# A graph network's second layer: five of 25 tiles summed by gathers that add in SBUF, the rest by matrix product

### What does this kernel compute?

```python
def _L1_gnn_ref(x, src, dst, W_conv, b_conv, W1, b1, W2, b2):
    ...
    h = x * jax.lax.rsqrt(out_deg)[:, None]
    h = h @ W_conv
    m = jax.ops.segment_sum(h[src], dst, num_segments=N, indices_are_sorted=True)
    h = m * jax.lax.rsqrt(in_deg)[:, None] + b_conv
    h = jax.nn.relu(h)
    h = jax.nn.relu(h @ W1.T + b1)
    return h @ W2.T + b2
...
x = _layernorm(x + _L0_gnn_ref(...))
x = _layernorm(x + _L1_gnn_ref(x, src, dst, ...))
x = _layernorm(x + _L2_gnn_ref(...))
x = _layernorm(x + _L3_gnn_ref(...))
```

### What does the change do?

The first group (the five tiles of lowest degree) leaves the matrix product. The stage before stores `h1` to DRAM as well, with a row of zeros for empty slots. In the second layer POOL, after its 25 gathers of x1, gathers for each of the five tiles one source row per slot into `few_sum`; every slot after the first is added to what lies in SBUF by the DMA (`compute_op=ALU.add`). The number of slots is 1 + 2 x `few_slots`, where `few_slots` is half of the highest degree in the fifth tile, rounded down. TensorE transposes the five sums into the bank that the rest of the layer reads. The groups are now finished in the order 1, 2, 0, 3, 4; the work between the blocks of group 3 is that of both group 2 and group 0, placed closer together. ACT's and VectorE's loops over groups are written out.

```diff
+    h1_dram = dram("h1_dram", (NP + 1, HID1), F32)
...
+                s(nc.vector.tensor_scalar(few_slots, ki[:, GT - 1:GT], 1, None, ALU.arith_shift_right))
...
+                    if g == 0:
+                        s(nc.vector.tensor_copy(few_src[:, :, :], work[:, at, :]))
...
+                    hold(sp, h1_ready, g * GT + (GT + 1))
+                    sp.dma_start(h1_rows[ds(g, 1), :, :, :].rearrange("o p t d -> p (o t) d"),
+                                 h1[:, ds(g * (GT * HID1), GT * HID1)].rearrange("p (t d) -> p t d", t=GT)).then_inc(h1_out, 16)
                 sp.wait_ge(x_in2, 16)
                 sp.wait_ge(x1_out, 16 * NG)
+                sp.wait_ge(h1_out, 16 * NG)
...
-                load_blocks(sp, wt3, block3_in, block_used)
+                load_blocks(sp, wt3, block3_in, block_used, 1, NG - 1)
...
+                few = pool.value_load(few_slots, min_val=1, max_val=(K - 1) // 2)
+
+                def stage_slot(k, half):
+                    nc.gpsimd.tensor_copy(few_stage[:, half, :], few_src[:, :, ds(k, 1)].rearrange("p t o -> p (t o)")
+                                          ).then_inc(few_staged, 1)
+
+                stage_slot(0, 0)
+                pool.wait_ge(few_staged, 1)
+                for i in range(GT):
+                    gather(few_sum[:, i, :], h1_dram, few_stage[:, 0, i:i + 1]).then_inc(few_land[i], 16)
+                stage_slot(1, 1)
+                with pool.Fori(0, few) as it:
+                    for half in range(2):
+                        hold(pool, few_staged, it * 2 + (half + 2))
+                        for i in range(GT):
+                            hold(pool, few_land[i], it * 32 + (16 * half + 16))
+                            gather(few_sum[:, i, :], h1_dram, few_stage[:, 1 - half, i:i + 1], compute_op=ALU.add
+                                   ).then_inc(few_land[i], 16)
+                        stage_slot(bounded(pool, it * 2 + (half + 2), 2, K - 1), half)
+                for i in range(GT):
+                    hold(pool, few_land[i], pool.snap(few * 32 + 16, min_val=48, max_val=1 << 20))
+                pool.sem_inc(few_ready, 1)
...
-                for t in range(NT):
-                    pool.wait_ge(p_ready, t + 2)
-                    scatter(p2_dram, node_of_rank[:, t, 0:1], big_a[:, t * D:(t + 1) * D]).then_inc(p_out, 16)
+                for s in range(NG):
+                    for i in range(GT):
+                        t = turn_of[s] * GT + i
+                        pool.wait_ge(p_ready, s * GT + i + 2)
+                        scatter(p2_dram, node_of_rank[:, t, 0:1], big_a[:, t * D:(t + 1) * D]).then_inc(p_out, 16)
...
+                def turn_few(g):
+                    scales(g)
+                    pe.wait_ge(scale_ready, g + 1)
+                    pe.wait_ge(few_ready, 1)
+                    for i in range(GT):
+                        last = nc.tensor.transpose(five[:, i * P:(i + 1) * P], few_sum[:, i, :], ident[:, :])
+                    last.then_inc(few_psum, 1)
...
+                spread, tight = (1, 3, 11, 12, 13, 15, 17, 19, 21), (1, 2, 6, 7, 8, 9, 10, 11, 12)
+                between = [[], steps_of(0, spread), steps_of(1, tight) + [(13, turn_few, 2)]
+                           + steps_of(2, (14, 15, 19, 20, 21, 22, 22, 23, 24)), steps_of(3, spread)]
                 pe.wait_ge(ones_set, 1)
-                for g in range(NG):
-
-                    pe.wait_ge(sum_read, g + 1)
+                for n, g in enumerate((1, 2, 3, 4)):
+
+                    pe.wait_ge(sum_read, 1 if g == 1 else place_of[g - 1] + 2)
                     for b in range(NT):
-                        if g > 0 and b in between:
-                            between[b](g - 1)
-                        pe.wait_ge(block3_in[b % WR], g * (16 * NT // WR) + 16 * (b // WR + 1))
+                        for at, one, s in between[n]:
+                            if at == b:
+                                one(s)
+                        pe.wait_ge(block3_in[b % WR], n * (16 * NT // WR) + 16 * (b // WR + 1))
...
-                with dve.Fori(0, NG) as g:
+                for g in range(NG):
+                    mine = turn_of[g]
...
+                    if mine > 0:
+                        dve.wait_ge(block_used, (mine - 1) * NT + (NT + WR))
+
+                        nc.vector.tensor_tensor(hmt[:, :].rearrange("p (h n) -> p h n", h=2), halves,
+                                                row.rearrange("p (h n) -> p h n", h=2), ALU.mult).then_inc(sum_read, 1)
+                    else:
+                        dve.wait_ge(few_psum, 1)
+                        nc.vector.tensor_tensor(hmt[:, :], five, row, ALU.mult).then_inc(sum_read, 1)
```

More of the change, by code:

```diff
@@ L124, in build @@
         deg_rank = sb("deg_rank", [P, NT])
-        plan = sb("plan", [1, 5 * NT + NG + 2], I32)
+        plan = sb("plan", [1, 5 * NT + NG + 2 + 1], I32)
         need, offs, windows = plan[:, 0:NT], plan[:, NT:2 * NT], plan[:, 2 * NT:3 * NT]
@@ L128, in build @@
         pna_rings, pna_quads = plan[:, 3 * NT + NG + 1:3 * NT + NG + 2], plan[:, 3 * NT + NG + 2:4 * NT + NG + 2]
-        pna_offs = plan[:, 4 * NT + NG + 2:]
+        pna_offs = plan[:, 4 * NT + NG + 2:5 * NT + NG + 2]
+        few_slots = plan[:, 5 * NT + NG + 2:]
         slot_k = sb("slot_k", [P, K])
+        few_src = sb("few_src", [P, GT, K], I32)
         tab_edge = sb("tab_edge", [P, NT, K, 2], I32)
@@ L191, in deviation, with gather @@
             nc.scalar.activation(dev[:, :], mv[:, :, 1], ACT.Sqrt, bias=eps[:, :]).then_inc(std_ready, 1)
-        def gather(to, table, index):
-            return nc.gpsimd.indirect_dma_start(to, None, table, IndirectOffsetOnAxis(ap=index, axis=0))
+        def gather(to, table, index, **how):
+            return nc.gpsimd.indirect_dma_start(to, None, table, IndirectOffsetOnAxis(ap=index, axis=0), **how)
         def scatter(table, index, rows, **how):
@@ L295, in _ @@
                 sp.dma_start(p2_dram[NP:NP + 1, :], lowrow[:, :]).then_inc(pads_out, 16)
+                sp.dma_start(h1_dram[NP:NP + 1, :], zeros[0:1, 0:HID1]).then_inc(pads_out, 16)
                 sp.wait_ge(pair_ready, 2)
@@ L308, in _ @@
                     sp.dma_start(rows[t], zeros[:, :]).then_inc(zero_out[t // ZG], 16)
-                sp.wait_ge(pads_out, 32)
+                sp.wait_ge(pads_out, 48)
                 sp.wait_ge(edges_out, 16)
@@ L662, in _ @@
                 s(nc.vector.tensor_scalar(tmp_i, tmp_i, 1, HALF, ALU.max, ALU.min))
+                s(nc.vector.tensor_scalar(few_slots, few_slots, 1, None, ALU.max))
                 s(nc.vector.tensor_scalar(windows, windows, 1, None, ALU.max))
@@ L829, in build @@
             "w_in2", "x_in2", "hid_psum", "hid_ready", "out_psum", "y_ready", "step2", "stored"))
-        x1_ready, x1_out, t_psum, t_ready, h_psum, h1_ready = (sem(n) for n in (
-            "x1_ready", "x1_out", "t_psum", "t_ready", "h_psum", "h1_ready"))
+        x1_ready, x1_out, t_psum, t_ready, h_psum, h1_ready, h1_out = (sem(n) for n in (
+            "x1_ready", "x1_out", "t_psum", "t_ready", "h_psum", "h1_ready", "h1_out"))
         var2, dev2 = sem("var2"), sem("dev2")
@@ L846, in _ @@
                 x1_rows = x1_dram.rearrange("(g t p) d -> g p t d", t=GT, p=P)
+                h1_rows = h1_dram[0:NP, :].rearrange("(g t p) d -> g p t d", t=GT, p=P)
                 sp.sem_inc(stored, 1)
@@ L986, in build @@
         x2t = psb3("x2t", [P, 2, GTP])
+        few_sum = psb3("few_sum", [P, GT, HID1])
+        few_stage = psb3("few_stage", [P, 2, GT], I32)
         block3_in = [sem(f"block3_in{i}") for i in range(WR)]
@@ L994, in build, with load_blocks @@
         var4, dev4 = sem("var4"), sem("dev4")
+        few_land = [sem(f"few_land{i}") for i in range(GT)]
+        few_staged, few_ready, few_psum = sem("few_staged"), sem("few_ready"), sem("few_psum")
         STEP4 = 7
+        turn_of = [1, 2, 0, 3, 4]
+        place_of = {g: s for s, g in enumerate(turn_of)}
         halves = banks[:, 0:2, 0:HGT]
-        def load_blocks(sp, ring, landed, used_sem):
+        def load_blocks(sp, ring, landed, used_sem, first, groups):
             by_group = dense[0:NP * NP, :].rearrange("(g i s p n) two -> g s p i (n two)", g=NG, i=GT, s=NT, p=P)
-            with sp.Fori(0, NG) as g:
+            with sp.Fori(0, groups) as g:
                 with sp.Fori(0, NT // WR) as q:
@@ L1006, in load_blocks @@
                         sp.dma_start(ring[:, j, :, :].rearrange("p (i n) two -> p i (n two)", i=GT),
-                                     by_group[ds(g, 1), ds(q * WR + j, 1), :, :, :].rearrange("a b p i n -> (a b p) i n")
+                                     by_group[ds(g + first, 1), ds(q * WR + j, 1), :, :, :].rearrange("a b p i n -> (a b p) i n")
                                      ).then_inc(landed[j], 16)
             for j in range(WR):
-                sp.wait_ge(landed[j], 16 * NT)
+                sp.wait_ge(landed[j], 16 * groups * (NT // WR))
```

(59 more changed lines are left out.)

### What does the profiler show before the change?

How to read it: one execution, slowest core, us unless ns; L and a number is a source line. 1 busy time by engine, 2 the same in 40 slices (tenths; PEclk the granted TensorE clock), 3 DMA queues, 4 the chain that set the end, 5 groups by cost and what they waited for, 6 DMA issues and landing times. The chain is left out here.

```text
span 2622.2 us, 40761 instructions
## 1 busy us (share of the span) xinstructions
PE 1877.3 (72%) x9488; PEld 1399.3 (53%) x9488; DVE 1445.1 (55%) x2454; ACT 537.6 (21%) x898; POOL 1210.8 (46%) x1333
## 2 busy tenths in 40 slices
PE   4000000899975548768997499999999999599997
PEld 4000000666653337635554478788888888366664
DVE  7768888777753323202322598888888786111111
ACT  0500000222211112201111234334444444000000
POOL 5374878767667710040001575555666666100000
PEclk9999999999997769879998799999999999799998
DMA  5888720677743240099993432222222233388884
GB/s 208 350 292 297 266 63 1 181 217 215 216 125 120 81 120 20 30 306 319 312 318 116 119 105 71 81 79 84 81 86 85 87 90 96 124 273 274 264 268 161
DMA packets 312597, 432.75 MB, mean 165 GB/s; under 512 B 33177, under 2 KB 284261, under 8 KB 305746
## 3 DMA queue, kind: packets, MB, share of 16 engines
q1 hardware_dynamic: 265618, 346.00, 40.2%
q0 software_dynamic: 46912, 85.94, 11.3%
HBM read 334.90 MB, written 97.01 MB: 165 GB/s over the span
## 5 line engine op out<-in xcount | busy, mean ns | idle before, releaser
L194 POOL DMA_INDIRECT big_a<-p_dram,pna_stage x480 | 456.2, 951 | 281.5 <-DVE banks L1455 150.8
L197 POOL DMA_INDIRECT dense<-dense_stage x456 | 477.1, 1046 | 175.4 <-issue 151.8
L613 PE MATMUL banks<-turned_w,xg 128*128 128x320 f32 x1000 | 302.7, 447 | 141.2 <-DVEq L785 122.3
L601 PE MATMUL banks<-ident,wt 128*128 128x128 f32 x625 | 98.6, 297 | 306.7 <-DMA wt<-dense 304.9
L1624 PE MATMUL banks<-wt,big_b 128*128 128x320 f32 x1000 | 285.2, 446 | 26.1 <-DMA big_b<-x_dram 22.5
L613 PEld LDWEIGHTS banks<-turned_w,xg 128*128 128x128 f32 x1000 | 184.9, 197 | 221.5 <-issue 168.7
L601 PEld LDWEIGHTS banks<-ident,wt 128*128 128x128 f32 x625 | 93.7, 206 | 326.6 <-issue 312.6
L797 DVE TENSOR_TENSOR big_b<-big_b,banks 128x640 f32<-128x640 f32 x250 | 205.3, 821 | 102.1 <-PE banks L613 64.3
L1624 PEld LDWEIGHTS banks<-wt,big_b 128*128 128x128 f32 x1000 | 189.2, 190 | 121.1 <-issue 31.3
L1497 ACT ACTIVATE m<-z 128x512 f32 x238 | 148.0, 630 | 330.3 <-PE banks L1554 270.7
L1533 PE MATMUL banks<-wpost,aggt 128*128 128x512 f32 x400 | 205.4, 595 | 0.0
(11 more groups left out here) (276 smaller groups left out, 2705.1 us busy)
## 6 DMA issues: line engine op xcount, KB each, us to landing
wt<-dense SPq DMA_DIRECT2D x375, 640.0 KB, 5.4
dense<-zeros SPq DMA_DIRECT2D x50, 1600.0 KB
big_a<-p_dram,pna_stage POOLq DMA_INDIRECT x480
dense<-dense_stage POOLq DMA_INDIRECT x456
big_b<-in_xT SPq DMA_DIRECT2D x1, 3200.0 KB, 13.8
big_c<-in_x SPq DMA_DIRECT2D x1, 3200.0 KB, 15.2
x_dram<-x1g SPq DMA_DIRECT2D x5, 640.0 KB, 3.3
big_b<-x_dram POOLq DMA_DIRECT2D x5, 640.0 KB, 6.9
```

The lines of the kernel that those rows point to most:

```text
L194: return nc.gpsimd.indirect_dma_start(to, None, table, IndirectOffsetOnAxis(ap=index, axis=0))
L197: return nc.gpsimd.indirect_dma_start(table, IndirectOffsetOnAxis(ap=index, axis=0), rows, None, **how)
L601: last = nc.tensor.transpose(flat[:, (q % 2) * 1024 + i * P:(q % 2) * 1024 + (i + 1) * P], wt[:, q, i, :, 0], ident[:, :])
L613: last = nc.tensor.matmul(banks[:, 4 + 2 * h + half, 0:HGT], xg[:, h * P:(h + 1) * P], turned_w[:, q, half * HGT:(half + 1) * HGT], start= ...
```

### How long did it take before?

| | |
|---|---|
| time, median of 3 runs | 2624.5 us (2620.42 to 2634.95) |
| the profiled execution | 2623.96 us, span 2622.2 us, mean granted clock 0.939 |
| busy share of the span | PE 72%, DVE 55%, ACT 21%, POOL 46% |
| second layer's stage | about 1118 to 1441 us of the span |
| DMA in the whole span | 432.75 MB, mean 165 GB/s |

### Faster or slower?

Faster: a run takes 0.71% less time than it did.

The changed kernel takes 2607.71 us (2599.05 to 2608.51, 5 runs) against 2624.5 us (2620.42 to 2634.95, 5 runs), a ratio of 0.9929 with a 95% interval of 0.9904 to 0.9953: 0.7% faster, some 17 us. The forecast was 2594 us, with a range of 2577 to 2622.

A forecast was written before the change was run, and what follows sets the result against it. TensorE and the loads, both nearly full, were taken as the bound. A 54 us period less, 13 us more in the third loop, 6 for loads, 3 for the store: 32 us off 2624.5. Predicted 2594 us, range 2577 to 2622.

The forecast's parts named there:

- A group is worth 54 us: Second layer's stage: taking one group of 25 blocks from TensorE and the loads makes it one period of 54 us shorter.
- The work between the blocks stays, and the third loop takes 67 us: Third loop: 35 us of blocks, two groups' work between them at 15 us each, 2 us of transposes: 67 instead of 54.
- The gathers end near 1250 us, 30 us ahead of TensorE: POOL's 65 to 75 gathers, 6.2 us a round of five, end near 1250 us; TensorE asks at about 1280 us.
- They slow the loads by some 6 us: The gathers' roughly 4.5 MB, read and added, slow the loads by some 6 us, marked as a guess.
- Rounds of 12 us, so that TensorE waits 56 us and the kernel gets slower: Slower case: adding gathers land slowly, 15 rounds of 12 us, sum ready at 1336 us, kernel about 2650 us; slower 0.10.
- The store adds 3 us: Ahead of the barrier: storing h1's last group takes about as long as the 3.3 us x1 store, counted as 3 us.

### Why the change gave 17 us

The main cause: taking five tiles out of the matrix product saved a loop of 52 to 54 us, and more than half of it was given back in the loop that took over the group's remaining work, which grew from 54 to 85.8 us. The stage of the second layer went from 331.2 to 308.1 us, and the experiments split that, in terms of the stage:

- Writing out the loops over groups, alone, in the kernel before: 7.7 us less (323.5 us).
- One loop less, at 52 us: 271.5 us. This is worked out and was not run.
- The gathers without the group's own work: the stage took 283.1 us when everything behind the sum was left out, so 11.6 us come back. TensorE's waits for loads are 12.2 us longer there than with the loops alone written out (46.0 against 33.8 us).
- The group's own work: 25.0 us from there to 308.1 us. The third loop alone is 27.6 us longer with it (85.8 against 58.2 us): TensorE is busy 22.5 us more in it (72.7 against 50.2) and waits 5 us more.

Outside the stage the store of `h1` ahead of the barrier adds 2.96 us. With the 2.9 us by which the stage before happened to run longer, this gives the 17 to 18 us of the profiled executions.

Point by point:

- "A group is worth 54 us": right in size. Part of the 54 was cost of the rolled loops, and went to that account: with the loops written out a group is 52 us.
- "The work between the blocks stays, and the third loop takes 67 us": this is the step that failed, by 19 us. That the work stays and fills the loop was right. Most of the miss is a term that the sum put at nothing: the 67 us were all busy time, and TensorE waited 13 us in the loop: 5.2 us for two layer norms, since only four blocks lay over each, 4.8 us for the sum, 1.7 us at the turn of the group and 1.1 us for the diagonals of the scaling. Another 3.3 us is clock (72.7 us busy, against 69.4 us in a kernel that held full clock through this loop). The work itself was only 2.4 us over the forecast (69.4 against 67), because two errors nearly cancelled. 1.40 us for a block was read from a block that stood alone after a wait; back to back, 16 matmuls (four blocks) took 4.65 us, so a block costs 1.16 us, 25 blocks are 29 us, and the work between them is 48.5 - 29 = 19.5 us a group at full clock, not 15. With only five plain gathers, and seven blocks instead of four over each norm, the loop took 76.4 us, which is 69.4 us of work and 7 of waits.
- "The gathers end near 1250 us, 30 us ahead of TensorE": wrong. Their number was right (65), their price was not: an adding gather kept POOL 1.54 us and not 0.94, with 0.30 us between them and about 1.2 us from round to round, in which POOL also copies the next row numbers, so a round of five took 10.1 us and not 6.2. The stage also began 6 us later in the trace. They ended at 1290 us, and TensorE waited 4.8 us and ran its next products near half clock (four matmuls of a block in 2.34 us instead of 1.29). With all 65 gathers but none adding, done by 1252 us, the loop took 81.5 us, and with five plain ones 79.4: some 4 to 6 us of this loop is the price of the adding gathers.
- "They slow the loads by some 6 us": a guess, and low by half. The first two loops alone took 6.1 us more than with five gathers, and with the group's own work left out all of them cost the stage 11.6 us.
- "Rounds of 12 us, so that TensorE waits 56 us and the kernel gets slower": the rounds came near (10.1 us), but there were 12 adding ones and not 15, and TensorE asked 10 us later than forecast, so the wait was 4.8 us.
- "The store adds 3 us": 2.96 us.
- Not foreseen: that writing out the loops would shorten each group by 1.8 us, most of it in TensorE's busy time, through its clock. It brought about half of the gain by the times (0.9962 of the kernel before, against 0.9929 for the whole change), and a third of it by the stages (7.7 of 23.1 us).

The direction was right and the measured time lies inside the range, partly by luck: the gain was little more than half of the forecast one (17 of 30 us), and 7.7 us of shorter loops, which the sum did not have, made up for part of the loop's miss.

The page "DMA: Bandwidth & Descriptors" of the Trainium skill, section "Issuing engines are not separate DMA queues", says that transfers from any engine end up on the same 16 DMA engines and interleave there. The traces agree: with 40 more gathers beside them the first two loops took 6.1 us longer. It doesn't say whether the bytes, the rows or the count sets the price; that the adding is not the main part of it is shown by the run with plain gathers (7.7 us for 58 of them), and the rest stays open.

The page "TensorE: Matmul & The Clock Gate" of the Trainium skill, section "Loop structure matters more than you think", says that the loop nest decides whether matmuls stay at full clock. Here the rolled loops of two other engines decided it: three groups in four at a granted clock of 0.97 with them, four in four at 1.00 without, in one execution each. That the longer wait at the group's turn is what lowers the clock fits most rows (2.17 us before, 1.78 us with the loops written out), but the group that kept full clock had waited 2.16 us, so this is not shown.

### What carries over to other kernels?

When a loop is nearly full on two resources, count what of a removed unit stays behind, and price it against the engine's cost back to back, not against an instruction that stood alone after a wait. Steps that are packed into fewer slots also need room for the chains of other engines between them: the waits for these were 5 us here, of which other places for the steps gave back 3. One more resource, POOL's time for an adding gather, set when the packed work could start. Split a change that bundles a structural move with a rewrite of loops: between a third and a half of this one's gain came from the second.

### What did the runs show of the hardware?

- POOL is busy 1.54 us for an indirect gather of 128 rows of 512 bytes that adds in SBUF, and 0.94 us for the same without adding.
- The adding gathers' packets were smaller and took more time in total. Packets, MB and share of the 16 engines' span for POOL's queue, in the same 81 us of the changed kernel and of the kernel with plain gathers, are below: 25.5% for 40 gathers is 8.3 us of packet time each (81 x 16 x 0.255 / 40), 14.6% for 56 is 3.4 us; a packet held 484 bytes on average (2.69 MB in 5562) against 2053 (3.64 MB in 1773). The loads were held up about as much by either. With the loads' own share of 88.6% the first window adds up to 114%, so packets of the two queues overlap in time, and this share does not tell what the loads lose.

```profile
q0 software_dynamic: 5562, 2.69, 25.5%
...
few_sum<-h_dram,few_stage POOLq DMA_INDIRECT x40, 6.5
```

```profile
q0 software_dynamic: 1773, 3.64, 14.6%
...
few_sum<-h_dram,few_stage POOLq DMA_INDIRECT x56, 5.8
```
